# Edge counts in half windows, and two more weighted blocks, in a three-layer graph network kernel

**Trace summary.** How to read it: one execution, slowest core, us unless ns; L and a number is a source line. 1 busy time by engine, 2 the same in 40 slices (tenths; PEclk the granted TensorE clock), 3 DMA queues, 4 the chain that set the end, 5 groups by cost and what they waited for, 6 DMA issues and landing times.

```text
span 1485.0 us, 27393 instructions
## 1 busy us (share of the span) xinstructions
PE 1205.5 (81%) x9615; PEld 978.6 (66%) x9615; DVE 1040.4 (70%) x2057; ACT 787.2 (53%) x1230; POOL 1006.6 (68%) x1044
## 2 busy tenths in 40 slices
PE   0257788888878988888887599899999797899996
PEld 0146577677767877776764376787777575777774
DVE  8597778787778878878789564655655455766665
ACT  5224544655555545554576654555555455666555
POOL 6677766676757775767677772777777517777773
PEclk9979999999999999999999899999999898999999
DMA  9549645655655664655467794676766657677763
GB/s 300 137 97 254 169 129 168 192 153 149 190 162 167 180 192 134 177 170 163 117 191 239 224 258 127 184 222 179 194 191 187 181 139 207 181 201 209 200 174 101
DMA packets 320638, 266.99 MB, mean 180 GB/s; under 512 B 32329, under 2 KB 298084, under 8 KB 320500
## 3 DMA queue, kind: packets, MB, share of 16 engines
q1 hardware_dynamic: 272836, 189.44, 43.4%
q0 software_dynamic: 33552, 69.34, 18.0%
q10 hardware_dynamic: 14112, 6.43, 1.5%
HBM read 212.08 MB, written 53.00 MB: 179 GB/s over the span
## 4 chain that ended last, share of the span: by engine, by line
PE 34%; POOL 22%; DVE 20%; issue 16%; ACT 5%; DMA 2%; DVEq 0%; SPq 0%; ACTq 0%; POOLq 0%
POOL Dg L1500 21%; PE ps L1305 9%; PE pc L1461 7%; PE ps L904 4%; PE pc L1265 4%; DVE Jt L1239 4%; DVE Rt L1225 3%; PE ps L995 3%; ACT Cb L1277 3%; DVE RW L1236 2%; DVE Rt L1236 1%; DVE OH L981 1%; PE ps L1057 1%; PE pc L1261 1%; PE pc L1263 1%
## 5 line engine op out<-in xcount | busy, mean ns | idle before, releaser
L879 POOL DMA_INDIRECT Dt<-h_d,idx x624 | 607.7, 974 | 256.9 <-issue 184.1
L1500 POOL DMA_INDIRECT Dg<-g_d,idx x390 | 373.5, 958 | 187.0 <-issue 145.9
L1461 PE MATMUL pc<-Kt,hi 128*128 128x512 f32 (+1 forms) x980 | 395.6, 407 | 23.9 <-DVE lo L1436 13.2
L1461 PE MATMUL pc<-Kt,lo 128*128 128x512 f32 (+1 forms) x980 | 378.6, 390 | 0.0
L1396 ACT ACTIVATE Kt<-Ut 128x2048 fp32r<-128x2048 uint8 (+1 forms) x140 | 254.5, 1822 | 78.4 <-PE pc L1461 63.7
L1394 DVE CAST Kt<-Ut 128x1536 fp32r<-128x1536 uint8 (+1 forms) x140 | 229.7, 1643 | 58.2 <-PE pc L1461 48.6
L1277 ACT ACTIVATE Cb<-pc 128x784 uint8<-128x784 f32 x304 | 239.7, 824 | 40.8 <-PE pc L1265 37.8
L1461 PEld LDWEIGHTS pc<-Kt,hi 128*128 128x128 f32 x980 | 189.8, 194 | 64.8 <-issue 22.0
L1461 PEld LDWEIGHTS pc<-Kt,lo 128*128 128x128 f32 x980 | 189.0, 193 | 33.7
L1239 DVE TENSOR_TENSOR Jt<-ps,keyT 128x1568 bf16<-128x1568 bf16 x204 | 195.9, 967 | 4.0 <-PE pc L1265 1.1
L1265 PE MATMUL pc<-Jt,Rt 128*128 128x196 bf16 x1216 | 148.3, 251 | 44.9 <-ACT Cb L1277 34.3
(11 more groups left out here) (162 smaller groups left out, 1531.1 us busy)
## 6 DMA issues: line engine op xcount, KB each, us to landing
Ut<-c_d SPq DMA_DIRECT2D x126, 448.0 KB
Dt<-in_ea SPq DMA_DIRECT2D x208, 192.0 KB
c_d<-Cb SPq DMA_DIRECT2D x38, 784.0 KB
Dq<-in_ea SPq DMA_DIRECT2D x77, 192.0 KB
Dt<-h_d,idx POOLq DMA_INDIRECT x624
g_d<-ht ACTq DMA_DIRECT2D x98, 64.0 KB
r_d<-rt SPq DMA_DIRECT2D x98, 64.0 KB
sp<-g_d SPq DMA_DIRECT2D x14, 448.0 KB, 4.0
```

Of the source, the lines that this page charges most:

```text
L879: e.indirect_dma_start(Dt[:, s, t, 0:128], None, h_d, bass.IndirectOffsetOnAxis(idx[:, c:c + 1], 0))\
L1461: last = e.matmul(pc[:, k % AHEAD, 0:n], part[:, q, :], Kt[:, t % NK, j - q0, 0:n], start=(x == 0 and t % 2 == 0 and j == 0 and part is hi ...
L1500: e.indirect_dma_start(Dg[:, s, t, :], None, (g1_d, g2_d)[L], bass.IndirectOffsetOnAxis(idx[:, c:c + 1], 0)).then_inc(s_gg[s], 16)
```

**Starting point.**

| | us |
|---|---|
| median of three runs | 1488.54 (1488.43 to 1491.74) |
| the profiled execution's own time | 1486.89 |
| its span | 1485.0 |
| TensorE busy | 1205.5 (81%) |
| VectorE busy | 1040.4 (70%) |
| GpSimd busy | 1006.6 (68%) |
| ScalarE busy | 787.2 (53%) |

**Computes.**

```python
h = relu(layernorm(x))
msg = (h @ W_i)[dst] + (h @ W_j)[src] + edge_attr @ W_e
x = x + segment_sum(edge_weight[:, None] * msg, dst) + h @ W_self      # L0

h = relu(layernorm(x))
for W_l, b_l, W_r in layers:                                           # two SAGE layers
    mean = segment_sum(h[src], dst) / max(count(dst), 1)[:, None]
    h = mean @ W_l.T + b_l + h @ W_r.T                                 # relu after the first
x = x + log_softmax(h)
```

**Patch.** A window of 128 slots is now two halves of 64 slots, each beginning at the first edge of a pair of nodes. The edge one-hot `Jt` has 98 columns (two nodes by 49 blocks) in place of 196, and each window has two products of 64 rows with 98 columns, into different banks of PSUM, in place of one product of 128 rows with 196. For weighted blocks the three parts of the edge weights are multiplied into `Jt` (98 columns) and not into `Rt` (128 columns). `BM` falls from 36 to 34, so 15 blocks are weighted and not 13; by the cover of the groups the first stage then has 49 groups with gathered rows (52 before). The counts' columns come out ordered by half, window and node, and `take` and the weighted blocks' eviction put them back in order. `level1` moves from bank `ps[0]` to `ps[1]`, the counts end eight groups ahead (six before), 33 dense units are placed in that time (27 before), six of seven row sets of the first layer are used in it, and the ticks and lags are set anew.

```diff
-BM = 36
+BM = 34
-GE = 6
+GE = 8
-GAPS = (5, 5, 6, 4, 4, 6)
-EVERY = 3
+GAPS = (5, 5, 8, 4, 4, 6)
+EVERY = 2
-WM = 1.5
+WM = 2.2
-NX = (5, 4)
+NX = (6, 4)
-NDEN = 27
+NDEN = 33
-    "block_sum.dve": -6, "hot.dve": -2, "block_norm.dve": -3, "count.act": 1,
-    "give.act": -1, "block_mix.act": 3, "load_q.dve": 3, "block_mix.dve": 1,
+    "block_sum.dve": -6, "hot.dve": -2, "block_norm.dve": -1, "count.act": 1,
+    "give.act": -1, "block_mix.act": 4, "load_q.dve": 3, "block_mix.dve": 3, "give_r.dve": 2,
-NJ = 3
-NR = 2
+NJ = 4
+NR = 3
...
-            bank = hand(0, s_pe, g + 1)
+            bank = hand(1, s_pe, g + 1)
...
-                    own = R[:, 8 * (i % 2):8 * (i % 2) + 8, :]
-                    for part, to in ((1, RW[:, m % 2, 0, :, :]), (2, RW[:, m % 2, 1, :, :]), (0, own)):
-                        e.tensor_tensor(pairs(to), pairs(own), each(wpp[:, part, 8 * (m % 4):8 * (m % 4) + 8, :], 64), ALU.mult)
-                if i >= NJ:
-                    e.wait_ge(s_cm, 2 * (i - NJ + 1))
-                e.tensor_tensor(pairs(Jt[:, i % NJ, :, :]), every(ip, 8), each(keyT[:, 8 * k:8 * k + 8, :], 98),
-                                ALU.is_equal).then_inc(s_jr, 1)
+                J = Jt[:, i % NJ, :, :]
+                found = e.tensor_tensor(pairs(J), every(ip[:, 0:98], 8), each(keyT[:, 8 * k:8 * k + 8, :], 49),
+                                        ALU.is_equal)
+                    for part, to in ((1, JW[:, m % 2, 0, :, :]), (2, JW[:, m % 2, 1, :, :]), (0, J)):
+                        found = e.tensor_tensor(pairs(to), pairs(J), each(wpp[:, part, 8 * (m % 4):8 * (m % 4) + 8, :], 49),
+                                                ALU.mult)
+                found.then_inc(s_jr, 1)
...
-                    dst = pc[:, 2 * (t % 2) + j // 2, 256 * (j % 2):256 * (j % 2) + 196]
-                    J = Jt[:, i % NJ, w, :]
-                    own = Rt[:, i // 2 % NR, w + 8 * (i % 2), :]
-                    if mine:
-                        e.matmul(dst, own, J, start=True, stop=False)
-                        e.matmul(dst, RW[:, m % 2, 0, w, :], J, start=False, stop=False)
-                        last = e.matmul(dst, RW[:, m % 2, 1, w, :], J, start=False, stop=True)
-                    else:
-                        last = e.matmul(dst, own, J, start=True, stop=True)
+                    products = [Jt[:, i % NJ, w, :]]
+                    if mine:
+                        products += [JW[:, m % 2, a, w, :] for a in range(2)]
+                    for a, J in enumerate(products):
+                        for h in range(2):
+                            slot = slice(64 * h, 64 * h + 64)
+                            to = pc[:, 2 * (t % 2) + h, 128 * j:128 * j + 128].rearrange("p (d q) -> p d q", d=2)
+                            last = e.matmul(to[:, :, 0:NB], Rt[slot, i // 2 % NR, w + 8 * (i % 2), :],
+                                            J[slot, :].rearrange("p (d q) -> p d q", d=2),
+                                            start=(a == 0), stop=(a == len(products) - 1))
...
-                o = 32 * (k % 4) + 16 * v
-                dst = Mt[:, :, o:o + 16] if mine else Cb[:, n % 2, :, o:o + 16]
-                src = pc[:, 2 * (t % 2):2 * (t % 2) + 2, :].rearrange("p x (w c) -> p (x w) c", c=256)[:, :, 0:196]
-                e.activation(dst.rearrange("p q (w d) -> p w q d", d=4),
-                             src.rearrange("p w (q d) -> p w q d", d=4), ACT.Copy).then_inc(s_ce, 1)
+                o = 16 * (k % 4) + 8 * v
+                dst = (Mt if mine else Cb[:, n % 2, :, :]).rearrange("p q (h c) -> p h q c", h=2)[:, :, :, o:o + 8]
+                src = pc[:, 2 * (t % 2):2 * (t % 2) + 2, :].rearrange("p h (c q) -> p h q c", c=8)[:, :, 0:NB, :]
+                e.activation(dst, src, ACT.Copy).then_inc(s_ce, 1)
```

More of the change, by code:

```diff
@@ L25 @@
 PADN = 6252
+LEADW = 64
 FAR = 30000
@@ L66 @@
 LAG = {
-    "block_sum.dve": -6, "hot.dve": -2, "block_norm.dve": -3, "count.act": 1,
-    "give.act": -1, "block_mix.act": 3, "load_q.dve": 3, "block_mix.dve": 1,
-    "count.pe": 1, "load_group.sp": 5, "load_group.dve": 1, "flip_weights.dve": 1, "node_counts.dve": 1,
+    "block_sum.dve": -6, "hot.dve": -2, "block_norm.dve": -1, "count.act": 1,
+    "give.act": -1, "block_mix.act": 4, "load_q.dve": 3, "block_mix.dve": 3, "give_r.dve": 2,
+    "count.pe": 1, "load_group.sp": 5, "load_group.dve": 1, "flip_weights.dve": 2, "node_counts.dve": 1,
     "node_counts.sp": 5,
@@ L100, in cover_blocks @@
         lo, hi = node_span(1536 * g, min(1536 * g + 1535, EP - 1))
-        hi = min(hi, PADN + 1)
+        hi = min(hi, PADN + 4)
         out.append((lo // 128, min((hi + 127) // 128, NB)))
@@ L107, in cand_start @@
 def cand_start(w):
-    return int(min(max((68 * w - 1030) // 128, 0), NT - NCAND))
-CI, CIO, CI32, CP, CP32, CDUM, CTHR, CT0, CLB, CUB, CC1, CC2 = np.cumsum(
-    [0, 128, 128, 32, 1, 1, 1, NWC, NWC, 1, 1, NWC]).tolist()
+    return int(min(max((68 * w - 996) // 128, 0), NT - NCAND))
+CI, CIO, CI32, CP, CP32, CDUM, CTHR, CN0, CT0, CLB, CUB, CC1, CC2 = np.cumsum(
+    [0, 128, 128, 32, 1, 1, 1, NWC, 2 * NWC, NWC, 1, 1, NWC]).tolist()
 NCON = CC2 + NWC
@@ L136, in constants @@
         t0 = np.array([cand_start(v) for v in w])
-        c[:, CTHR + k] = 4 * w
+        c[:, CTHR + k] = 4 * w + 2
+        c[:, CN0 + 2 * k] = 4 * w
+        c[:, CN0 + 2 * k + 1] = 4 * w + 2
         c[:, CT0 + k] = t0
@@ L146, in layout @@
     srcp = np.concatenate([src, np.zeros(pad, np.int32)])
-    dstp = np.concatenate([dst, np.full(pad, PADN, np.int32)])
+    dstp = np.concatenate([dst, np.full(pad // 2, PADN, np.int32), np.full(pad - pad // 2, PADN + 2, np.int32)])
     ewp = np.concatenate([ew, np.zeros(pad, np.float32)])
@@ L150, in layout @@
     srcf = np.concatenate([srcp, np.zeros(256, np.int32)])
+    ewf = np.concatenate([ewp, np.zeros(256, np.float32)])
+    srcl, dstl, ewl = [np.concatenate([np.full(LEADW, v, a.dtype), a]) for a, v in ((srcf, 0), (dstf, FAR), (ewf, 0))]
     def fold(a):
@@ L157, in layout @@
     chk[:, KA:KA + 832] = dstf[(NT * p)[:, None] + np.arange(832)[None]]
-    chk[:, KB:KB + 831] = dstf[(NT * p)[:, None] + 128 + np.arange(831)[None]]
+    chk[:, KB:KB + 831] = dstf[(NT * p)[:, None] + LEADW + np.arange(831)[None]]
     v = np.minimum(3 * p[:, None] + np.arange(3)[None], NV - 1)
@@ L182, in layout @@
         "dsr": dstp.reshape(NT, 128),
[L183 to L186, removed]
+        "rec": np.ascontiguousarray(np.stack([srcl, dstl], 1).reshape(-1, 1)),
+        "rcw": np.ascontiguousarray(np.stack([srcl, dstl, ewl.view(np.int32)], 1).reshape(-1, 1)),
+        "eww": ewf.reshape(-1, 1),
         "wts": np.concatenate([ws, wm[0:D], wm[D:2 * D], wm[2 * D:], w1l.T, w1r.T, w2l.T, w2r.T], 1),
@@ L235, in build @@
         iota = con[:, CIO:CIO + 128]
-        ip = ps[3][:, :].bitcast(BF16)[:, 0:196]
+        ip = ps[3][:, :].bitcast(BF16)[:, 0:128]
         wpp = ps[3][:, :].bitcast(BF16)[:, 512:704].rearrange("p (a w two) -> p a w two", w=32, two=2)
@@ L267, in build @@
         Cb = sb("Cb", [128, 2, NB, 128], U8)
-        Jt = sb("Jt", [128, NJ, 8, 196], BF16)
+        Jt = sb("Jt", [128, NJ, 8, 98], BF16)
         Rt = sb("Rt", [128, NR, 16, 128], BF16)
-        RW = sb("RW", [128, 2, 2, 8, 128], BF16)
+        JW = sb("JW", [128, 2, 2, 8, 98], BF16)
         Sq = sb("Sq", [128, 2, 12, 32], F32)
@@ L320, in build @@
         wewr = wew[:, :, :].rearrange("p k (s three) -> p k s three", three=3)
-        dix, wre, i196 = scope(("dix", [128, NIDX - NT], I32), ("wre", [128, NMW], F32), ("i196", [128, 196], BF16))
+        dix, wre, i128 = scope(("dix", [128, NIDX - NT], I32), ("wre", [128, NMW], F32), ("i128", [128, 128], BF16))
         Mt = sb("Mt", [128, NB, 128], F32)
@@ L357, in build @@
         xb = blocks(A["x"])
-        rec2 = A["rec"].rearrange("(e two) o -> e (two o)", two=2)
+        rec2 = A["rec"][2 * LEADW:, :].rearrange("(e two) o -> e (two o)", two=2)
         def common_sp(e):
@@ L398, in checks @@
                 e.tensor_reduce(wv[:, 31:32], ck1[:, 0:831], AX.X, ALU.add)
-                e.tensor_scalar(ck2[:, 0:831], chk[:, KA:KA + 831], 2, None, ALU.arith_shift_right)
-                link(e, e.tensor_scalar(ck3[:, 0:831], chk[:, KB:KB + 831], 2, None, ALU.arith_shift_right))
+                e.tensor_scalar(ck2[:, 0:831], chk[:, KA:KA + 831], 1, None, ALU.arith_shift_right)
+                link(e, e.tensor_scalar(ck3[:, 0:831], chk[:, KB:KB + 831], 1, None, ALU.arith_shift_right))
                 link(e, e.tensor_tensor(ck1[:, 0:831], ck2[:, 0:831], ck3[:, 0:831], ALU.is_equal))
@@ L711, in build @@
                              "s_x1", "s_q2", "s_r2")]
-        s_iv, s_tab, s_tt, s_te, s_cn, s_cr, s_jr, s_cm, s_ce, s_sq1, s_q1, s_qe, s_mm = [
-            sem(n) for n in ("s_iv", "s_tab", "s_tt", "s_te", "s_cn", "s_cr", "s_jr", "s_cm", "s_ce", "s_sq1", "s_q1",
+        s_iv, s_tab, s_tt, s_te, s_tw, s_cn, s_cr, s_jr, s_cm, s_ce, s_sq1, s_q1, s_qe, s_mm = [
```

(68 more changed lines are left out.)

**Effect.** New time over old: 0.9954, so close to no change.

The changed kernel takes 1483.32 us (median; 1480.53 to 1485.68) where the kernel before takes 1488.32 us in the same comparison: a ratio of 0.9954, with a 95% interval of 0.9937 to 0.9970. It is faster by 0.5%, not by the 3% that was forecast.

The account below looks back on a forecast made before the run. It took GpSimd's gather queue to bound the first stage: 45 us for gathers, 4 for dense units and some 5 for VectorE's slack off 1488 gave 1434, plus 8 for denser TensorE made 1442 us, range 1395 to 1500.

Parts of the forecast that it names:

- the 8 us it took back for TensorE: Whole-kernel sum: 8 us added back to 1434 us because TensorE becomes denser, giving 1442 us.
- The prediction's first step: First stage: GpSimd's gather queue ends it, so 36 fewer gathers at 1.25 us take 45 us off.
- VectorE's slack: Whole-kernel sum: some 5 us of gain given for VectorE's lighter load.
- The pair of half products: TensorE's window products: two 64-row products cost no more than the 128-row product they replace, 85 ns.
- The rival of the prediction: TensorE's window products: half weight loads run serially, 170 ns instead of 85, over 200 us added, about 1560 us; slower 0.23.
- 24 us of weighted products and 16 us of edge products: TensorE, two more weighted blocks: 196 products at 0.12 us and 192 edge products at 0.085 us added.
- a gain of 4 us: Six dense units moved before the second stage: 21 pairs of 0.40 us, 8 us, counted half.
- The prediction's 75 us less: VectorE's edge one-hot: half the elements, 196 us falls by about 75 us, off the path while GpSimd leads.

**Why the prediction went wrong.**

**The main cause.** The change joins a part that gains 71 us with two that lose 64. Half windows with the new order of the work (ticks and lags, the counts ending earlier), without the rest, took 1423 us against 1494 for the kernel before on the same chip. Adding the two weighted blocks to that brought it to 1472 (+49). Adding the dense units moved ahead gives the changed kernel, 1% more by the ratios (+15). What is left is the measured 0.5%. The forecast had these three parts at about -5, -37 (the 8 us it took back for TensorE set beside the blocks) and -4 us: the gain was far larger than it thought, and both of the other parts were losses. That the time still came out inside the range of 1395 to 1500 us is luck, because the errors cancelled.

**What leads the first stage.** The prediction's first step was that GpSimd's gather queue ends the stage, so that 36 fewer gathers are worth 45 us and work added to TensorE hardly counts. That step failed. The gathers' 67 us of waits for the first-level products (TensorE's sums of gathered rows, which free the gather buffers) were the sign: they are TensorE running late, and the gathers follow it. In the changed kernel, with 36 gathers fewer and TensorE as busy as before (1208.2 us for 1205.5), the waits rose from 67 to 92 us and the last gather came 23 us sooner and not 45. With 600 of its 1470 weighted matmuls left out they fell to 27 us, and the kernel gained about 69 us for 66 us less TensorE busy time. With half windows alone no wait for TensorE is left and all 624 gathers start by 840 us: only there do the gathers run at their own pace, which the prediction assumed from the start. TensorE's busy share does not show who leads. From 100 to 700 us it read 505 of 600 us before, 512 with half windows alone and 510 with the two more blocks; and these 84 to 85% are no ceiling, since with every edge product issued twice it read 545.

**The pair of half products.** The prediction let a pair cost what one product of 128 rows had cost, 85 ns, and so gave the half windows nothing but VectorE's slack. A pair takes 45 ns: each half product has 98 columns where the old product had 196, and the two halves run beside each other. The trace records their starts 3 to 4 ns apart and the next pair 45 ns later (400.209 and 400.212 us, then 400.254). For the 2464 window products of before, 40 ns less each is about 98 us of TensorE's time, and the traces bear it out: the edge products keep TensorE busy for 270 us before and for 173 us with half windows alone. This was the large term, and it was set to zero. Of these 97 us only 43 show in TensorE's whole busy time (1205.5 to 1162.9); where the rest went was not followed. With every edge product issued twice (282 us of edge products) the kernel went from 0.953 back to 0.996 of the time before, and the gathers' waits from none to 65 us. The rival of the prediction, half products whose weight loads run one after another, did not happen: the loads of the two halves, recorded with 92 to 96 ns each, start 3 to 4 ns apart. The Trainium skill, "TensorE: Matmul & The Clock Gate", section "Part 3: Packing small matmuls — row/col tiling", says that matmuls in different row groups of the array run concurrently and that weight loads overlap matmuls of another row group. The trace agrees, with the starts 3 to 4 ns apart and 45 ns a pair.

**The two more weighted blocks.** The prediction counted 24 us of weighted products and 16 us of edge products for them, set them beside a queue it thought in the lead, and took back only 8 us. The size was near: TensorE's busy time differs by 40.5 us (1203.4 for 1162.9). But none of it is hidden: the blocks cost 49.0 us, the gathers' waits for TensorE rose from none to 98 us, and the last counts come 49 us later, 801.9 for 752.8. Why 40.5 us of busy time cost 49 is open. The 36 gathers that these blocks save bring nothing beside that: the last of 588 starts at 881 us with the blocks, the last of 624 at 840 us without them. What the 36 gathers would be worth without the added TensorE work, no run shows. Spreading the counts over 42 groups and not 40 brought nothing back (a ratio of 0.9837 for 0.9856, not told apart).

**The dense units moved ahead.** The prediction gave them a gain of 4 us. They cost 15. The second layer waits for the first layer's gathers and sums, and the sums' places in TensorE's order are counted in dense units from the first one that is left. With six units gone from the front the sums stood three double units later, the gathers stopped 24 us for their buffers, and 11 us of head start at the second stage's begin were gone at the second layer's (1218 for 1216 us). Putting the sums back where they had stood, and nothing else, gave about 9 us. The other 6 are not clear of noise. The price was a little low too: the prediction took 0.40 us for a pair of dense products from the row of one of the two, where the two together keep TensorE busy for 0.50 us (488 us for 980 pairs before); this moves its sum by 1 us.

**VectorE.** The prediction's 75 us less were measured (117 for 196 us of one-hots). That they lie mostly off the path fits the run with TensorE's products doubled: most of the gain was gone though VectorE kept its relief. No run takes VectorE's relief, or the new orders, away by itself.

**What to carry to other kernels.**

When an engine's queue shows waits for a second engine's products, the second engine leads there, even if it reads 85% busy. Work taken from the first is then partly lost to longer waits (25 of 45 us here), and work added to the second comes back in the time (49 us here for 40.5 us of work). Two products of 64 rows and 98 columns, on the two halves of the rows, took 45 ns together here where one of 128 rows and 196 columns took 85, so price such a pair before anything else. Time parts of a change that pull in different directions one by one: here a gain of 71 us stood beside 64 us of losses. And after moving work across a stage's border, look again at whatever was placed by counting from that border.

**What the runs showed of the hardware.**

The granted TensorE clock falls toward the end of the counts and stays low into the first dense products: its mean is 0.70 from 760 to 820 us in the changed kernel (0.97 before in the same stretch). It is 0.98 from 700 to 740 us and 0.74 from 740 to 797, where TensorE is busy 42 of 57 us in short bursts and waits for ScalarE's evictions 13.4 us, and 0.50 from 797 to 805, behind the last counts. TensorE's timeline after a wait of 6.77 us that ended at 817.04:

```profile
817.75 0.63 PE L1479 MATMUL pc<-Kt,lo 128*128 128x512 f32 x1
818.17 0.63 PE L1479 MATMUL pc<-Kt,hi 128*128 128x512 f32 x1
...
821.06 0.39 PE L1479 MATMUL pc<-Kt,hi 128*128 128x512 f32 x1
821.29 0.39 PE L1479 MATMUL pc<-Kt,lo 128*128 128x512 f32 x1
```

The 512-column products begin 0.42 us apart at first, which is the 1.2 GHz level, where the granted clock is 0.50, and 0.23 us apart from 820.6 us on, the 2.4 GHz level (0.99). With half windows alone and every edge product issued twice, TensorE was busy 545 of 600 us from 100 to 700 us at a mean clock of 0.99, where the changed kernel had 513 at 0.95.
